# Product with v over 128 partitions at once, one broadcast for q and k, and another order of SyncE's queue

### Which function is being tuned?

```
q = layernorm(silu(conv(h @ Wq)));  k = layernorm(silu(conv(h @ Wk)))   # 16 heads of 128
v = h @ Wv;  gate = silu(h @ Wg);  beta = sigmoid(h @ Wb + bb)
step: S = (1 - b) * S + b * outer(v_t, k_t);  o_t = S @ q_t              # state 0 at each sequence's start
x = x + (o * gate) @ Wo
x = x + ffn(dense(x) + adapter(x))
```

### What does the change do?

- The weighted scores of a unit are written as four 128x128 blocks that are zero off their two 64x64 diagonal blocks (decay_bd, cleared once). VectorE writes them with two operations, one for each half of the partitions. The product with v is four matmuls over 128 partitions and 128 columns into one ring bank, in place of eight over 64 partitions and 64 columns into two banks; the gating is one operation of 128x512 in place of two of 128x256.
- sq_q and sq_k are views of one tile, and one DMA spreads a row pair for q and k: two broadcasts of 512 KB in place of four of 256 KB, for means and for deviations.
- In SyncE's queue the means' round trip goes ahead of the load of wq, and the loads of sets (v, o, w2) that stood at the head of a slot go behind both. The next group's conditional weights are fetched two at a time in slots 10 to 13, not all eight in slot 13.
- The adapter's product is scaled in its bank, without the tile xam.

```diff
         y = {n: sb(f"y_{n}", [P, Y_RING, GROUP]) for n in "qk"}
-        sq = {n: sb(f"sq_{n}", [P, 2, GROUP]) for n in "qk"}
+        sq_both = sb("sq_both", [P, 2, 2, GROUP])
+        sq = {n: sq_both[:, :, i, :] for i, n in enumerate("qk")}
         rstd = sb("rstd", [P, GROUP])
         keep = sb("keep", [P, 2, HALF])
         decay = sb("decay", [P, HALF])
+        decay_bd = sb("decay_bd", [P, GROUP])
         gt = sb("gt", [P, GT_RING, GROUP])
 
...
+        def pair_rows(rows, u):
+
+            return rows[2 * u:2 * u + 2, :].rearrange("(o x) t -> o x t", o=1).broadcast_to([P, 2, GROUP])
...
                 if g == 1:
                     sp.wait_ge(*made("sw", 0, KC - 1))
+                    sp.wait_ge(S["gamma_out"], 16)
...
-            def load_cond(g):
+            def load_cond(g, pair):
                 sp.wait_ge(*made("cond", g - 1, HT - 1))
-                for b in range(ROWS):
+                for b in (2 * pair, 2 * pair + 1):
                     subj = sp.value_load(subj_row[0:1, bass.ds(g * ROWS + b, 1)], min_val=0, max_val=cond_w.shape[0] - 1)
                     at = L * (b % 2)
...
             def send_means(m):
                 sp.wait_ge(S["mean_kept"], m + 1)
-                for j in range(4 if m else 0):
-                    sp.wait_ge(S[f"m_in_{'qk'[j % 2]}{j // 2}"], 16 * m)
+                for u in range(2 if m else 0):
+                    sp.wait_ge(S[f"m_in{u}"], 16 * m)
                 sp.dma_start(m_rows, rstd[0:P:32, :]).then_inc(S["m_out"], 16)
                 sp.wait_ge(S["m_out"], 16 * (m + 1))
-                for j in range(4):
-                    x_ = "qk"[j % 2]
-                    if m:
-                        sp.wait_ge(S[f"n_{x_}"], 2 * m - 1 + j // 2)
-                    sp.dma_start(sq[x_][:, j // 2, :], m_rows[j:j + 1, :].broadcast_to([P, GROUP])
-                                 ).then_inc(S[f"m_in_{x_}{j // 2}"], 16)
+                for u in range(2):
+                    for x_ in "qk" if m else "":
+                        sp.wait_ge(S[f"n_{x_}"], 2 * m - 1 + u)
+                    sp.dma_start(sq_both[:, u], pair_rows(m_rows, u)).then_inc(S[f"m_in{u}"], 16)
 
             def send_rstd(m):
                 sp.wait_ge(S["rr"], m + 1)
-                for j in range(4 if m else 0):
-                    sp.wait_ge(S[f"r_in_{'qk'[j % 2]}{j // 2}"], 16 * m)
+                for u in range(2 if m else 0):
+                    sp.wait_ge(S[f"r_in{u}"], 16 * m)
                 sp.dma_start(r_rows, rstd[0:P:32, :]).then_inc(S["r_out"], 16)
                 sp.wait_ge(S["r_out"], 16 * (m + 1))
-                for j in range(4):
-                    x_ = "qk"[j % 2]
-                    sp.dma_start(sq[x_][:, j // 2, :], r_rows[j:j + 1, :].broadcast_to([P, GROUP])
-                                 ).then_inc(S[f"r_in_{x_}{j // 2}"], 16)
+                for u in range(2):
+                    sp.dma_start(sq_both[:, u], pair_rows(r_rows, u)).then_inc(S[f"r_in{u}"], 16)
...
             for U in range(SLOTS):
                 g, h = divmod(U, H)
-                if g < GROUPS and h in (0, 4) and g * SETS + h // 4 >= SETS:
-                    for part in range(SET):
-                        load_v(g * SETS + h // 4, part)
-                if h == 2 and 1 < g < GROUPS:
-                    for part in range(SET):
-                        load_o(g * SETS - 1, part)
-                if h == 6 and 1 <= g < GROUPS:
-                    for part in range(SET):
-                        load_w2(g - 1, part)
                 if U == UNITS + 1:
...
                 if U < H - 1:
                     split_traffic(U)
-                if H <= U + 1 < UNITS:
-                    load_head("q", U + 1)
                 if U % 2 == 0 and ROWS_SP <= U <= UNITS:
                     send_means(U // 2 - 1)
                 if H <= U + 1 < UNITS:
+                    load_head("q", U + 1)
                     load_head("k", U + 1)
+                if g < GROUPS and h in (0, 4) and g * SETS + h // 4 >= SETS:
+                    for part in range(SET):
+                        load_v(g * SETS + h // 4, part)
+                if h == 2 and 1 < g < GROUPS:
+                    for part in range(SET):
+                        load_o(g * SETS - 1, part)
+                if h == 6 and 1 <= g < GROUPS:
+                    for part in range(SET):
+                        load_w2(g - 1, part)
                 if U % 2 and ROWS_SP <= U <= UNITS + 1:
...
                         save_out(g - 1, t)
+                if h in (10, 11, 12, 13) and g + 1 < GROUPS:
+                    load_cond(g + 1, h - 10)
                 if h == 13 and g + 1 < GROUPS:
                     load_x(g + 1)
-                    load_cond(g + 1)
...
             def scan(u):
                 dve.wait_ge(S[f"keep_in{u % 2}"], 32 * (u // 2 + 1))
                 if u:
-                    dve.wait_ge(*made("pv", u - 1))
+                    dve.wait_ge(S["weighed"], 2 * u)
                 V.tensor_tensor_scan(decay[:], keep[:, u % 2, :], ident_in[:].rearrange("p a b -> p (a b)"),
                                      0.0, ALU.mult, ALU.add).then_inc(S["scanned"], 1)
...
             def weigh(u):
                 dve.wait_ge(S["scores"], u + 1)
                 dve.wait_ge(S["scanned"], u + 1)
-                V.tensor_tensor(decay[:], m0[:, 0:HALF], decay[:], ALU.mult).then_inc(S["weighed"], 1)
+                if u:
+                    dve.wait_ge(*made("pv", u - 1))
+                else:
+                    dve.wait_ge(S["setup_pool"], 9)
+                for b in range(2):
+                    half = slice(b * L, (b + 1) * L)
+                    V.tensor_tensor(even_odd(decay_bd[half, :], b), m0[half, 0:HALF].rearrange("p (i t) -> p i t", t=L),
+                                    decay[half, :].rearrange("p (i t) -> p i t", t=L), ALU.mult).then_inc(S["weighed"], 1)
 
             def gate_out(u):
                 dve.wait_ge(*made("pv", u))
                 dve.wait_ge(S["gated"], u + 1)
                 t = gt[:, u % GT_RING, :]
-                for b, bank_ in enumerate((ring_bank("pv", u, 0), m0)):
-                    th = even_odd(t, b)
-                    V.tensor_tensor(th, bank_[:, 0:HALF].rearrange("p (i t) -> p i t", t=L), th, ALU.mult
-                                    ).then_inc((taken_sem("pv", u), S["og_odd"])[b], 1)
+                V.tensor_tensor(t, ring_bank("pv", u, 0)[:], t, ALU.mult).then_inc(taken_sem("pv", u), 1)
 
             for t in range(HT):
...
+                    act.dma_start(sq_both[:, u], pair_rows(m_rows, u)).then_inc(S[f"m_in{u}"], 16)
...
             def gated_hi(u):
                 act.wait_ge(*taken("pv", u))
-                act.wait_ge(S["og_odd"], u + 1)
                 if u >= OG_RING:
...
                 pe.wait_ge(S["aff_k"], u + 1)
                 if u:
-                    pe.wait_ge(S["og_odd"], u)
+                    pe.wait_ge(S["weighed"], 2 * u)
                 cq, ck = (y[x_][:, u % Y_RING, :] for x_ in "qk")
                 for b in range(ROWS):
                     cols, at = slice(b * L, (b + 1) * L), L * (b % 2)
...
             def attend(u):
                 s, j = divmod(u, SET)
-                pe.wait_ge(S["weighed"], u + 1)
+                pe.wait_ge(S["weighed"], 2 * u + 2)
                 pe.wait_ge(*taken("v", s, HT - 1))
                 free_bank("pv", u)
-                for b in range(ROWS):
-                    at, cols = L * (b % 2), slice(b // 2 * L, (b // 2 + 1) * L)
-                    mm = T.matmul((ring_bank("pv", u, 0), m0)[b % 2][:, cols], v[at:at + L, s % 2, b // 2, j * P:(j + 1) * P],
-                                  decay[at:at + L, cols], start=True, stop=True)
+                for i in range(HT):
+                    cols = slice(i * P, (i + 1) * P)
+                    mm = T.matmul(ring_bank("pv", u, 0)[:, cols], v[:, s % 2, i, j * P:(j + 1) * P], decay_bd[:, cols],
+                                  start=True, stop=True)
                 mm.then_inc(made_sem("pv", u), 1)
 
...
                 sc = ad_scale[:, b0:b0 + HROWS].rearrange("p (b o) -> p b o", o=1)
-                V.tensor_tensor(rows8(xam[:]), rows8(ring_bank("xa", g, i)[:, 0:HALF]), sc.broadcast_to([P, HROWS, L]),
-                                ALU.mult).then_inc(taken_sem("xa", g, i), 1)
-                dve.wait_ge(*taken("xa", g, i))
+                down = ring_bank("xa", g, i)[:, 0:HALF]
+                V.tensor_tensor(rows8(down), rows8(down), sc.broadcast_to([P, HROWS, L]), ALU.mult).then_inc(S["xam_mul"], 1)
+                dve.wait_ge(S["xam_mul"], 2 * g + i + 1)
                 if i:
                     dve.wait_ge(*made("h", g, 1))
-                V.tensor_copy(xam_hi[:], xam[:]).then_inc(S["xam_hi"], 1)
+                V.tensor_copy(xam_hi[:], down).then_inc(S["xam_hi"], 1)
                 dve.wait_ge(S["xam_hi"], 2 * g + i + 1)
```

(34 more changed lines are left out.)

### What does the profiler show before the change?

The page is one execution under the profiler, slowest core; times in us unless marked ns, Lnnn a source line. Parts: engine busy times, 40 slices in busy tenths (PEclk is TensorE's granted clock), DMA queues, the critical chain, the costliest instruction groups (busy, mean ns, idle before and its releaser), DMA issues. The chain is left out here.

```text
span 2543.3 us, 38355 instructions
## 1 busy us (share of the span) xinstructions
PE 2444.2 (96%) x14263; PEld 1847.0 (73%) x14292; DVE 1625.5 (64%) x2653; ACT 1073.2 (42%) x1615; POOL 786.1 (31%) x636
## 2 busy tenths in 40 slices
PE   6889999999999999999999999999999999999996
PEld 5667777777777777777777777777777777777764
DVE  3666665676567666676556766667566676667663
ACT  4554543534444343443434434444344433444331
POOL 3465532232232222232233232232232232232241
PEclk9999999999999999999999999999999999999997
DMA  6788867576566776666676676666766577566660
GB/s 228 243 306 285 275 212 240 170 246 241 184 229 197 231 226 210 199 204 224 212 234 196 203 245 221 212 203 200 260 203 219 170 244 240 186 223 203 228 198 25
DMA packets 326962, 551.38 MB, mean 217 GB/s; under 512 B 98354, under 2 KB 122970, under 8 KB 326778
## 3 DMA queue, kind: packets, MB, share of 16 engines
q1 hardware_dynamic: 315778, 529.75, 62.6%
q10 hardware_dynamic: 11000, 19.18, 2.4%
HBM read 495.08 MB, written 53.74 MB: 216 GB/s over the span
## 5 line engine op out<-in xcount | busy, mean ns | idle before, releaser
L559 POOL TENSOR_TENSOR og_lo<-gt,og_hi 128x512 fp32r<-128x512 f32 x128 | 180.8, 1413 | 1105.2 <-ACT og_hi L1073 1105.2
L1143 PE MATMUL pj_a<-ht_hi,wg 128*128 128x512 f32 x1024 | 361.4, 414 | 16.0 <-DMA wg<-parts_g 12.7
L1143 PE MATMUL pj_a<-ht_hi,wq 128*128 128x512 f32 x1024 | 354.4, 407 | 7.2 <-issue 3.2
L837 DVE SCALAR_TENSOR_TENSOR y_q<-pj_a,conv,y_q 128x504 f32<-128x504 f32 (+2 forms) x384 | 281.1, 732 | 125.0 <-ACT y_q L1049 115.7
L1143 PE MATMUL pj_b<-ht_hi,wk 128*128 128x512 f32 x1024 | 346.3, 399 | 6.3 <-DMA wk<-parts_k 6.3
L1143 PE MATMUL ring<-wv,ht_hi 128*128 128x512 f32 x1024 | 319.8, 394 | 1.3 <-POOL wv L549 1.3
L837 DVE SCALAR_TENSOR_TENSOR y_k<-pj_b,conv,y_k 128x504 f32<-128x504 f32 (+2 forms) x384 | 281.4, 733 | 52.6 <-ACT y_k L1049 43.5
L555 POOL TENSOR_TENSOR y_k<-y_k,sq_k 128x512 f32<-128x512 f32 x128 | 171.7, 1342 | 457.8 <-DMA sq_k<-m_rows 457.2
L1143 PE MATMUL ring<-wo,og_hi 128*128 128x512 f32 x992 | 312.6, 396 | 0.0
L1143 PEld LDWEIGHTS pj_b<-ht_hi,wk 128*128 128x128 f32 x1024 | 192.1, 188 | 103.8 <-issue 49.5
L1143 PEld LDWEIGHTS pj_a<-ht_hi,wg 128*128 128x128 f32 x1024 | 198.5, 194 | 64.8 <-DMA wg<-parts_g 14.0
(11 more groups left out here) (198 smaller groups left out, 4649.5 us busy)
## 6 DMA issues: line engine op xcount, KB each, us to landing
wq<-parts_q SPq DMA_DIRECT2D x112, 512.0 KB, 4.2
wk<-parts_k SPq DMA_DIRECT2D x112, 512.0 KB, 6.3
wg<-parts_g SPq DMA_DIRECT2D x112, 512.0 KB, 6.0
wv<-parts_v SPq DMA_DIRECT2D x112, 512.0 KB, 6.5
wo<-parts_o SPq DMA_DIRECT2D x108, 512.0 KB, 6.6
sq_q<-m_rows SPq DMA_DIRECT2D x110, 256.0 KB, 3.6
sq_k<-m_rows SPq DMA_DIRECT2D x110, 256.0 KB, 4.5
sq_q<-r_rows SPq DMA_DIRECT2D x110, 256.0 KB, 3.5
```

Of the source, the lines that this page charges most:

```text
L559: G.tensor_tensor(og_lo[:, u % OG_RING, :], gt[:, u % GT_RING, :], og_hi[:, u % OG_RING, :].bitcast(F32), ALU.subtract).then_inc(S["oglo"], 1)
L837: V.scalar_tensor_tensor(out=yy[:, :, k:], in0=pp[:, :, :L - k], scalar=conv[:, i, h, 3 - k:4 - k], in1=yy[:, :, k:], op0=ALU.mult, op1=AL ...
L1143: last = T.matmul(psum, a, b, start=start and n == 0 and m == 0, stop=stop and n == len(pairs) - 1 and m == 2)
```

### What were the times without the change?

| | before |
|---|---|
| time, median of 3 runs | 2547.58 us (2545.19 to 2547.93) |
| profiled execution, its own time | 2545.06 us |
| its span | 2543.3 us |
| TensorE busy, whole span | 2444.2 us (96%) |
| TensorE busy from 740 to 2430 us | 1671.65 of 1690 us, granted clock 1.00 |
| VectorE / ScalarE / GpSimd busy | 64% / 42% / 31% |
| DMA engines, mean busy share from 740 to 2430 us | 0.65, 215 GB/s |
| TensorE waited for weights: wg, wk | 12.7 us in 9 waits, 6.3 us in 8 waits |
| weighing the scores (L865), VectorE | 128 operations of 418 ns |
| gating the product (L873), VectorE | 256 operations of 419 and 413 ns |
| ordinary step from one 512-column matmul of a projection to the next | 0.23 us |
| a 128x512 product of VectorE (L714) | 682 ns |
| load of a head's wq / wk, issue to landing | 4.2 / 6.3 us, 512 KB each |

### What happened to the run time?

The kernel now needs 1.6% less time.

| | before | after |
|---|---|---|
| time, median | 2546.39 us (2544.25 to 2547.93) | 2506.72 us (2499.25 to 2510.1) |
| ratio, with its 95% interval | | 0.9841 (0.9817 to 0.9864) |
| profiled execution, its span | 2543.3 us | 2504.7 us (its own time 2506.47) |
| TensorE busy | 2444.2 us | 2406.3 us |
| TensorE idle in the span | 99.1 us | 98.4 us |

The change saves 39.7 us, 1.6%. TensorE's busy time fell by 37.9 us and its idle time hardly at all, so at first sight the whole saving is work that left its stream. The experiments show that the idle time would have grown, to 114.9 us, without the queue's part of the change.

What follows compares the result with a forecast made beforehand. TensorE was taken to bound the kernel, busy 1671.65 of 1690 us. From 2547.6 us, 33 for the product and 4 for the queue came off and 1 for VectorE was added: about 2511 us, range 2494 to 2534.

Steps and rivals of the forecast that it cites:

- The price of the product: TensorE's product with v: 1.15 us in place of 1.36, following slow step shrinks too; saves 0.26 us a unit, 33 us.
- The queue: SyncE's queue: most of 6.3 us of wk waits goes, little of wg's 12.7; 5 us gained, 1 us lost on wq.
- The feared stall: wq issued after the means' round trip: in some 55 even slots q's projection waits, giving 2565 us; chance of slower 0.06.
- VectorE: Weighing with two operations, gating with one: 35 us more busy time at 64% load, costing perhaps 1 us in the last units.

### Why was the prediction right, and where its terms were off?

The prediction was 2511 us with a range of 2494 to 2534 us; the kernel took 2506.7 us. It argued that TensorE bounds the kernel, that a cheaper product with v shortens its stream, and that the order of SyncE's queue adds little. The direction and the bounding engine were right. The main cause of the measured outcome is that TensorE no longer changes between 64 and 128 active partitions around the product with v; this takes 0.34 us from its stream in most of the 128 units (a unit is one head of one group of tokens), 37.9 us of its busy time in all, and the queue's part of the change keeps late weights from taking half of it back.

**The price of the product.** The prediction took 0.114 us for a record of 128 partitions by 128 columns from other matmuls of the kernel before; in the changed kernel it is 0.111 us. The stretch it was read from, 1234.81 to 1238.47 us, ends at a product over 64 partitions, so it holds one slow step: its first 31 steps are 0.1115 us each and the last is 0.21. It summed the price to a saving of 0.26 us a unit, 33 us; measured are 0.34 us in the median unit, 0.32 on average over those without waits, and 37.9 us less busy time of TensorE. The term was under-sized at the trailing end. From the last matmul ahead of the product to the second one behind it, the prediction's terms give 0.23 + 0.92 + 0.28 = 1.43 us, and 1.35 was measured: the eight records and two ordinary steps of 0.23 us, with nothing slow left. It had taken 0.05 us off the step behind the first matmul of q. That step hardly changed, 0.33 us before and 0.32 after; the first matmul of q starts earlier instead, 0.80 us behind the first product record where it was 1.04.

**What in the product saves.** The records themselves save nothing. Before, two records over 64 partitions, one to each bank, start together, and a pair follows the next in 0.112 us (1518.53 to 1519.20 us is six such steps):

```profile
1518.53 0.27 PE L1360 MATMUL ring<-decay,v 64*128 64x64 f32 x1
1518.54 0.27 PE L1360 MATMUL m<-decay,v 64*128 64x64 f32 x1
...
1519.20 0.27 PE L1360 MATMUL ring<-decay,v 64*128 64x64 f32 x1
```

Now there are eight records in place of eight pairs, 0.111 us each. The gain is where the partitions change: the step into the product was 0.32 us and not 0.23, the first pair took 0.16 us and not 0.11, and the rest lies behind the last pair. Three kernels with no, two and four changes of partitions in a unit show 1.35, 1.69 and 2.03 us for the same stretch, 0.17 us a change, and the one with four, which did half of the blocks in the new way, took 2582.3 us, longer than the kernel before. The Trainium skill, page "TensorEngine Tiling (Array Packing)", section "Key Properties", says that changing the tiling mode drains TensorE; the traces agree in that each change costs time, 0.17 us here. They don't show the drain itself, nor tell it apart from a cost of the second bank. The same section says that different tiles can load weights and multiply in parallel. The traces agree with that too: two 64-partition records start within 0.01 us of each other and a pair takes as long as one record over 128 (0.112 and 0.111 us).

**The queue.** The prediction counted 5 us gained from waits for wk and 1 us lost. Taken alone with the old product, the queue's changes measured 2538.3 us against 2546.2, 8 us. But with the old queue and the new product the kernel took 2527.3 us, not 2506.7: the queue is worth some 20 us there. This step failed in its size because it took the waits for weights from the kernel before, as if they were fixed. Each slot became shorter and the loads did not (wk 6.3 us to landing before, 6.4 with the new product): waits for wk grew from 6.3 to 14.2 us and for wg from 12.7 to 17.6 us. With the broadcasts for q and k alone put back to four of 256 KB, the kernel took 2519.0 us, with 12.8 us more of waits for wq and wg; with the loads of sets (2 MB of weights for v, o or w2) alone put back ahead, 2517.1 us, with intervals that overlap, of which the waits for weights show only 3.3 us. The merging of the broadcasts, which the prediction did not price at all, is the one part of the queue whose effect is clear of the noise and comes with waits for weights of its size.

**The feared stall.** The strongest way to slower was that wq, issued only after the means' round trip, would be late in even slots. In the changed kernel no wait for wq is among TensorE's waits, although SyncE holds wq back while it waits 298.2 us for the means (50.6 before). The round trip itself got short, 1.70 us in a slot where the old queue with the new product took 6.34, since neither a set nor wq stands just ahead of it, and SyncE's waits for it fell from 220.6 to 95.6 us. The slack is thin: with four broadcasts wq was waited for 8.2 us. And with wq put ahead of the round trip again the kernel took 2497.8 us, which is not told apart from 2506.7 and speaks against any gain from the means' new place. The price of this way, 2565 us, is about 1 us in each of 55 slots on top of 2511; with 1 us more than the 0.26 us saved, as it was worded, it would be about 2580 us.

**VectorE.** The prediction counted 35 us more work and 1 us of cost. The work was right (weighing 53.5 to 107.2 us, gating 106.4 to 88.1 us, 35.4 us more). The cost was under-sized: TensorE's waits for weighed scores and for xq, another tile of VectorE's, rose from 11.6 to 21.3 us, 9.7 us, and those for VectorE's y_q from 3.1 to 8.7. Leaving one weighing operation out took 4.0 us off in the medians, inside the intervals, so the share that is due to the weighing is not settled; with the old product and the new queue, without that work, xq was already waited for 17.0 us, so a part of it comes from TensorE reaching those points sooner.

**The sum.** TensorE's busy time fell by 37.9 us and its idle time by 0.7, together the 38.6 us by which the span fell. Inside the idle time the waits moved by more than the prediction said and nearly cancelled: 6.3 us for wk and 8.2 us for GpSimd's y_q and y_k went (19.6 to 11.4), 15.3 us for VectorE's tiles came, and those for wg stayed. That the total came out so near, 2511 for 2506.7 us, is in part luck: the product's term was some 5 us too small, and the net of queue and VectorE, 3 us in the prediction, was 0.7.

### What carries over to other kernels?

Price a small matmul with its two ends, from the last ordinary matmul ahead of it to the second one behind it: a short group in another partition shape may cost more at its ends than inside. When the bounding engine's stream gets shorter, recompute which loads are still in time; a wait of 6 us in the old kernel says little about the new one. In an in-order queue the number of DMAs ahead of an urgent load counts, not only their bytes: the same 1 MB of broadcasts in four DMAs took 1.75 us to issue and in two 0.80.

### What did the runs show of the hardware that was not expected?

- Over 128 partitions, an f32 record of 64 columns takes as long as one of 128 (0.112 and 0.111 us): halving the columns and doubling the matmuls took the kernel from 2506.7 to 2605.3 us. Both load 128 columns of weights. The Trainium skill, page "TensorE: Matmul & The Clock Gate", section "Step-by-step: what each phase is for", says that the time of a weight load scales with its column count and not with its rows; the equal pace agrees with a stream paced by such loads, though no run varied them.
- A change between 64 and 128 active partitions, with the two output banks of the 64-partition form, costs 0.17 us of TensorE's stream at a granted clock of 1.00 (1.35, 1.69 and 2.03 us with none, two and four).
- VectorE takes 419 ns for 256 columns on 64 partitions and 418 ns on 128.
